# Nine groups' embedding sides ahead of the first gates, and picked rows carried in two parts of a word

### What does this kernel compute?

```python
e = emb[x + offsets]                       # (2048, 24, 32)
z = e.mean(axis=2)
A = relu(relu(z @ se_w1.T) @ se_w2.T)      # gates, 24 -> 3 -> 24
v = e * A[:, :, None]
def _bilinear(t, bl_W, bl_b):              # 276 pairs of fields i < j
    vi, vj = t[:, I_IDX, :], t[:, J_IDX, :]
    p = (jnp.einsum('bpe,pef->bpf', vi, bl_W) + bl_b) * vj
    return p.reshape(t.shape[0], -1)
p = concatenate([_bilinear(e, bl_W, bl_b), _bilinear(v, bl_W, bl_b)], axis=1)
h = bn_relu(p @ w1 + b1, g1, be1)          # 17664 -> 64, batch norm over the 2048 samples
h = bn_relu(h @ w2 + b2, g2, be2)          # 64 -> 32
out = sigmoid((h @ w3 + b3).squeeze(1))
```

### What was edited?

Rows of chunk 0: the upper 16 bits of each word are picked in one PSUM bank as bf16, and the two lower bytes (the higher one times 256, as bf16) in another; ScalarE makes these byte parts and copies the lower bank out as integers, and VectorE joins the banks by a bitwise or. Tables 1 and 3 are loaded from ScalarE's DMA queue. Block 0's embedding side is split into high and low parts before its gates exist and copied into `stack`. The first nine groups are filled, multiplied and contracted in two passes, side 0 around the making of the first gates and side 1 after them. A stack copy starts with the high parts without waiting for the low ones. Matmuls without a use (`warm_up`, more of `keep_awake`) are added, and one copy of the batch statistics is moved ahead of the last chunk's end.

```diff
-ROWS_AT = ((8, 20, 44), (8, 24, 46), (12, 34, 50))
+EARLY = 9
+EARLY_PLACES = 4
+ROWS_AT = ((11, 22, 44), (8, 24, 46), (12, 34, 50))
...
             load_table(0)
             sp.dma_start(gate_down[:].rearrange("p j r -> p (j r)"), down).then_inc(down_in, 16)
-            load_table(1)
             sp.dma_start(w_low, pair_weights).then_inc(w_in, 16)
             sp.dma_start(up_raw, up).then_inc(up_in, 16)
-            for J in range(2, NB):
+            for J in (2, 4, 5):
                 load_table(J)
...
+            def build_early(k):
+                i = early_fields[k]
+                sp.wait_ge(early_low, 1)
+                for q in range(4):
+                    sp.dma_start(stack[q * E:(q + 1) * E, field_at(i, 0)[1], 0, :].bitcast(F32),
+                                 early_parts[i * E:(i + 1) * E, q % 2, :].bitcast(F32)).then_inc(early_in[k], 16)
...
-            for c in range(W_PIECES):
-                spread_weights(c)
+            spread_high(0)
+            spread_low(0)
+            for c in range(1, W_PIECES):
+                spread_high(c)
+            build_early(0)
+            spread_low(1)
             load_mlp_late(0)
+            build_early(1)
+            for c in range(2, W_PIECES):
+                spread_low(c)
+            build_early(2)
+            build_early(3)
             load_mlp_late(1)
...
-                sp.wait_ge(lo_ready, n * NB + I + 1)
...
+                sp.wait_ge(hi_ready, n * NB + I + 1)
+                for q in (0, 2, 1, 3):
+                    if q == 1:
+                        sp.wait_ge(lo_ready, n * NB + I + 1)
+                    if n == 0 and I == 0:   # only side 1 is left to copy
...
+            def early_fill(g):
...
+                nc.tensor.matmul(early_bank(g), pairW[:, tile * PARTS:(tile + 1) * PARTS],
+                                 stack[:, field_at(i, 0)[1], 0, :], start=True, stop=True).then_inc(early_y, 1)
+            def early_contract(g):
+                if g == 0:
+                    pe.wait_ge(mlpW_in[0], 16)
+                pe.wait_ge(early_taken, g + 1)
+                nc.tensor.matmul(acc(0)[0:M1, :], mlpW[:, g, 0, :], early_product(g),
+                                 start=(g == 0), stop=False).then_inc(early_free, 1)
...
-                parts = (upper(tables[J]), upper(rests[J % PART_SLOTS]), lows[J % PART_SLOTS])
+                parts = ((upper_bank, upper(tables[J]), True, True),
+                         (lower_bank, lower[J % PART_SLOTS][:, 0, :], True, False),
+                         (lower_bank, lower[J % PART_SLOTS][:, 1, :], False, True))
...
             gate_hidden(NPAIR - 1, 0)
+            for g in range(4, EARLY):
+                early_contract(g - 4)
+                early_fill(g)
+            early_contract(EARLY - 4)
             pe.wait_ge(up_ready, 2)
-            for k in range(NPAIR):
-                fill_gates(k, k, 0)
-            for k in range(Y_SLOTS):
-                pe.wait_ge(vn_ready, k + 1)
-                fill(steps[k], k)
+            fill_gates(0, 1, 0)
+            early_contract(EARLY - 3)
+            early_contract(EARLY - 2)
+            pe.wait_ge(early_taken, EARLY - 1)
+            fill_gates(1, 2, 0)
+            early_contract(EARLY - 1)
+            fill_gates(2, 0, 0)
+            for g in range(6):
+                late_fill(g)
+            for g in range(3):
+                late_contract(g)
...
-            keep_awake(6)
+            keep_awake(10)
...
         def _(act):
+            act.wait_ge(x_in, 16)
+            for J in (1, 3):
+                nc.scalar.dma_start(table_places(J), table_rows(J)).then_inc(table_in[J], 16)
...
+            def cut_table(J):
+                act.wait_ge(table_in[J], 16)
+                if J >= PART_SLOTS:
+                    act.wait_ge(hot_used, PICK * (J - PART_SLOTS + 1))
+                for to, (k, worth) in enumerate(((1, 256.0), (0, 1.0))):
+                    nc.scalar.activation(lower[J % PART_SLOTS][:, to, :], byte_of(tables[J], k), ACT.Copy, scale=worth
+                                         ).then_inc(parts_ready, 1)
+            def take_lower(J):
+                act.wait_ge(hot_used, PICK * (J + 1))
+                nc.scalar.copy(EV[:, ev_slot(J, 0), 0, :].bitcast(I32), Y[J % 2][:, 1, :]).then_inc(lower_taken, 1)
...
+            take_spread(0)
+            take_spread(1)
+            cut_table(0)
+            for J in range(1, NB):
+                if J == 1:
+                    cut_table(1)
+                take_spread(2 * J)
+                take_spread(2 * J + 1)
+                take_lower(J - 1)
+                if J + 1 < NB:
+                    cut_table(J + 1)
+                if J == 1:
                     act.wait_ge(w_in, 16)
                     nc.scalar.copy(w_high, w_low).then_inc(hi_w, 1)
...
-                nc.vector.tensor_tensor(rest, table, upper(table), ALU.subtract).then_inc(rest_done, 1)
-                dve.wait_ge(rest_done, J + 1)
-                nc.vector.tensor_tensor(lows[J % PART_SLOTS], rest, upper(rest), ALU.subtract).then_inc(parts_ready, 1)
+            def make_whole(J):
+                dve.wait_ge(lower_taken, J + 1)
+                rows_of = EV[:, ev_slot(J, 0), 0, :].bitcast(I32)
+                done = nc.vector.tensor_tensor(rows_of, Y[J % 2][:, 0, :].bitcast(I32), rows_of, ALU.bitwise_or)
+                done.then_inc(row_whole, 1)
...
+            for g in range(3):
+                early_multiply(g)
             sum_hidden(0)
+            for g in range(3, 6):
+                early_multiply(g)
             split_hidden(0)
-            gate_blocks(0, 0, 0)
+            early_multiply(6)
+            first_gate(0)
+            early_multiply(7)
             low(0, 0)
-            for k in range(1, NPAIR):
-                gate_blocks(k, k, 0)
+            early_multiply(8)
+            first_gate(1)
+            dve.wait_ge(early_free, EARLY)
+            gate_blocks(1, 2, 0)
+            gate_blocks(2, 0, 0)
+            for g in range(EARLY):
+                if g == 6:
+                    low(1, 0)
+                late_multiply(g)
```

More of the change, by code:

```diff
@@ L10 @@
 BF16 = mybir.dt.bfloat16
+U8 = mybir.dt.uint8
 ALU = mybir.AluOpType
@@ L180, in full_steps @@
         found = []
-        for g in range(NG):
+        for g in range(0 if n else EARLY, NG):
             found += [("rows", k) for k in range(NPAIR) if ROWS_AT[n][k] == g]
@@ L265, in build @@
         tables = [spare_mlp[:, k * TABLE:(k + 1) * TABLE] for k in range(NB)]
[L266 to L268 removed]
+        lower = [spare_mlp[:, (NB + k) * TABLE:(NB + k + 1) * TABLE].bitcast(BF16).rearrange("p (two n) -> p two n", two=2)
+                 for k in range(PART_SLOTS)]
         hots = [spare_hl[0:VP, k * HOT // 2:(k + 1) * HOT // 2].bitcast(BF16) for k in range(HOT_SLOTS)]
@@ L329, in build @@
         mixed_in = sem("mixed_in")
+        early_high, early_low, early_in = sem("early_high"), sem("early_low"), [sem(f"early_in{k}") for k in range(4)]
+        early_y, early_taken, early_free = sem("early_y"), sem("early_taken"), sem("early_free")
+        first_gated = sem("first_gated")
         y_done, q_done, q_free = sem("y_done"), sem("q_done"), sem("q_free")
@@ L346, in nat_slot, with table_rows, table_places @@
             return ((n - 1) * NB + J) % NAT_BLOCKS
+        def table_rows(J):
+            first = J * FIELDS_PER_BLOCK * vocab
+            return emb[first:first + FIELDS_PER_BLOCK * vocab, :].rearrange(
+                "(f p k) e -> p f (k e)", f=FIELDS_PER_BLOCK, p=VP)
+        def table_places(J):
+            return tables[J].rearrange("p (f k) -> p f k", f=FIELDS_PER_BLOCK)
         mlp_groups = [range(c * NG // MLP_PIECES, (c + 1) * NG // MLP_PIECES) for c in range(MLP_PIECES)]
@@ L426, in mix_blocks @@
                 done = n * len(mixed_groups) + P
-                if done:
+                if not done:
+                    for k in range(4):
+                        sp.wait_ge(early_in[k], 64)
+                else:
                     sp.wait_ge(q_done, (n * NG + mixed_groups[P - 1] if P else (n - 1) * NG + mixed_groups[-1]) + 1)
@@ L527, in fill_products @@
                         pe.wait_ge(stack_in[field_at(i, n)[1]], stack_landed(i, n))
+                        if n == 0 and i in early_fields:
+                            pe.wait_ge(early_in[early_fields.index(i)], 64)
                     if n == 0:
@@ L537, in contract @@
             def contract(g, n):
-                if n == 0 and g in [part.start for part in mlp_groups]:
+                if n == 0 and g in [part.start for part in mlp_groups[1:]]:
                     pe.wait_ge(mlpW_in[[part.start for part in mlp_groups].index(g)], 16)
@@ L548, in contract, with late_fill, late_contract @@
                 mm.then_inc(q_free, 1)
+            def early_fill(g):
+                _, ((i, tile),), _ = groups[g]
+                if g == first_of_field[i]:
+                    pe.wait_ge(early_in[early_fields.index(i)], 64)
```

(142 more changed lines are left out.)

63 lines of the change are left out of this document (36 added, 27 removed).

### Where does the old version spend its time?

One profiled execution on the slowest core, in us unless ns is written; L12 is line 12 of the kernel. 1 busy time (PEld: TensorE's weight loads), 2 busy tenths in 40 slices (PEclk: granted clock), 3 DMA queues, 4 the chain that ended last, 5 costly groups with the idle time before them and its releaser, 6 DMA issues.

```text
span 552.3 us, 6952 instructions
## 1 busy us (share of the span) xinstructions
PE 509.2 (92%) x2506; PEld 215.1 (39%) x2506; DVE 449.7 (81%) x419; ACT 72.6 (13%) x83; POOL 289.3 (52%) x297
## 2 busy tenths in 40 slices
PE   3879739999989999999999899999999999999995
PEld 1323224344433344444434344444444444444442
DVE  4799748779869878878799697978898988999853
ACT  3422310010020011010110012010120200000004
POOL 6877777777777777777777777774000000000000
PEclk9989959999999999999999999999999999999998
DMA  6579969735555776185465944555548663647800
GB/s 144 151 164 206 213 184 275 197 86 141 128 136 128 185 173 157 33 203 118 109 150 126 215 120 113 121 125 127 129 104 196 144 139 74 141 101 163 192 17 1
DMA packets 49295, 77.70 MB, mean 141 GB/s; under 512 B 14514, under 2 KB 22122, under 8 KB 48110
## 3 DMA queue, kind: packets, MB, share of 16 engines
q1 hardware_dynamic: 40046, 72.53, 54.2%
q0 software_dynamic: 9216, 4.74, 5.5%
HBM read 14.30 MB, written 0.01 MB: 26 GB/s over the span
## 4 chain that ended last, share of the span: by engine, by line
PE 73%; DVE 8%; SPq 8%; DMA 7%; ACT 2%; issue 1%; DVEq 0%; ACTq 0%
PE sums L546 41%; PE Y L532 26%; SPq L412 6%; DMA mlpW<-in_emb 3%; DVE HL L810 2%; PE Y L600 2%; DVE Q L859 2%; DMA EV<-EV 2%; DMA stack<-HL 2%; PE sums L510 1%; PE Y L501 1%; SPq L366 1%; PE Y L519 1%; DVE mlpW L797 1%; PE Y L647 1%
## 5 line engine op out<-in xcount | busy, mean ns | idle before, releaser
L859 DVE SCALAR_TENSOR_TENSOR Q<-Y,pair_bias,EV 128x1024 f32<-128x1024 f32 x264 | 324.6, 1278 | 62.8 <-PE Y L532 40.7
L485 POOL DMA_INDIRECT nat<-in_emb,xs x288 | 287.3, 997 | 87.8 <-issue 87.5
L546 PE MATMUL sums<-Q,mlpW 128*64 128x512 f32 x1104 | 258.9, 601 | 0.0
L532 PE MATMUL Y<-stack,pairW 128*128 128x512 f32 x624 | 177.6, 417 | 14.9 <-issue 7.0
L532 PEld LDWEIGHTS Y<-stack,pairW 128*128 128x128 f32 x624 | 108.8, 190 | 115.0 <-issue 71.3
L546 PEld LDWEIGHTS sums<-Q,mlpW 128*64 128x64 f32 x1104 | 70.3, 136 | 139.5 <-issue 127.0
L713 ACT CAST HL<-EV 128x1024 fp32r<-128x1024 f32 x24 | 25.0, 1047 | 167.4 <-DMA stack<-HL 153.6
L600 PE MATMUL Y<-HL,mlpW 125*32 125x512 bf16 x480 | 36.9, 434 | 5.2 <-DVE HL L810 5.1
L810 DVE TENSOR_SCALAR HL<-Q,H 125x2048 bf16<-125x2048 f16 x48 | 32.9, 751 | 0.4 <-PE Y L600 0.3
L686 ACT COPY EV<-Y 128x1024 f32<-128x1024 f32 x12 | 12.2, 1015 | 142.1 <-PE Y L501 109.8
L840 DVE TENSOR_TENSOR HL<-EV,HL 128x1024 fp32r<-128x1024 f32 x24 | 29.2, 1216 | 1.1 <-ACT HL L713 1.1
(11 more groups left out here) (62 smaller groups left out, 93.7 us busy)
## 6 DMA issues: line engine op xcount, KB each, us to landing
stack<-HL SPq DMA_DIRECT2D x368, 128.0 KB
mix<-EV SPq DMA_DIRECT2D x24, 256.0 KB
nat<-in_emb,xs POOLq DMA_INDIRECT x288
mlpW<-in_mlp_weights SPq DMA_DIRECT2D x3, 1088.0 KB, 17.2
EV<-EV SPq DMA_DIRECT2D x24, 128.0 KB, 2.6
mlpW<-in_emb SPq DMA_DIRECT2D x6, 500.0 KB
pairW<-Q SPq DMA_DIRECT2D x8, 320.0 KB, 6.6
pairW<-EV SPq DMA_DIRECT2D x8, 320.0 KB, 12.8
```

Of the source, the lines that this page charges most:

```text
L485: nc.gpsimd.indirect_dma_start(nat[:, nat_slot(J, n), t, r * E:(r + 1) * E], None, emb, bass.IndirectOffsetOnAxis(ap=xs[:, n * TB + t, f:f ...
L532: mm = nc.tensor.matmul(Y[slot][:, s, :], pairW[:, tile * PARTS:(tile + 1) * PARTS], stack[:, field_at(i, n)[1], s, :], start=(k == 0), st ...
L546: mm = nc.tensor.matmul(acc(n)[s * M1:(s + 1) * M1, :], mlpW[:, g, s, :], Q[:, where, s, :], start=(g == 0), stop=(g == NG - 1))
L859: nc.vector.scalar_tensor_tensor(out=Q[:, at % Q_SLOTS, :, :], in0=Y[slot][:], scalar=pair_bias[:, g:g + 1], in1=second, op0=ALU.add, op1= ...
```

### How long did it take before?

| | |
|---|---|
| time, median of 3 runs | 556.38 us (554.96 to 560.16) |
| profiled execution, its own time | 554.1 us |
| its span, granted TensorE clock | 552.3 us, 0.978 of full |
| TensorE busy | 509.2 us, 92% |
| VectorE busy | 449.7 us, 81% |
| ScalarE busy | 72.6 us, 13% |
| GpSimd busy | 289.3 us, 52% |
| chain that ended last | PE 73%, DVE 8%, SP's queue 8%, DMA 7% |
| TensorE busy in 65 to 80 us | 0.91, 2.90 and 0.00 of each 5 us |
| granted clock in 70 to 85 us, per 5 us | 0.51, 0.50, 0.63 |
| TensorE busy in 110 to 150 us | 40.00 of 40 us |
| ScalarE copy of 125x1024 (L666), mean | 1012 ns |

### Did it help?

The edit cost 1.0% of the run time.

| | before | after |
|---|---|---|
| median of 12 runs each | 555.93 us | 562.1 us (558.02 to 567.77) |
| ratio | | 1.0102, 95% interval 1.0074 to 1.0130: slower by 1%, clear of the noise |
| profiled execution, span | 552.3 us | 556.2 us |
| granted clock in the span | 0.978 | 0.997 |
| DVE / ACT busy | 449.7 / 72.6 us | 441.1 / 84.2 us |

The profiled execution of the change is its fastest (558.02 us, clock 0.997; the other eleven ran at 0.985 to 0.993), so the traces differ by 3.9 us where the medians differ by 6.2. The ratio leaves out the change's one execution in the slower state, that of 567.77 us; the medians are over all twelve.

A forecast was written before the change was run, and what follows sets the result against it. The serial chain before TensorE's steady work was taken to bound the kernel, with the swap as limit: landing near 87 instead of 98.9 us gives 11 to 12 us, the end under 1; from 556.4 that leaves about 545, range 538 to 552.

The forecast's parts named there:

- The cuts go to ScalarE, which has room: Row picking: moving two cuts off VectorE saves about 1.8 us a table; picking ends at about 57 us, 8 us earlier.
- The path from there to the first late fill: After picking ends at about 57 us, late fills start near 72 us instead of 80.7.
- Two tables on ScalarE's DMA queue: Table loads: the third table's landing at 25.6 us should come earlier, but little was expected from it.
- This is the limit: Swap before the eleventh group: lands near 87 us instead of 98.9, giving 11 to 12 us.
- the strongest way to the other side: Early steps wait for first contraction weights on a full DMA queue; gates slip 15 us, end near 560; slower by over 1% 0.05.
- One side alone costs TensorE about as much as both: Early contractions: three groups with both sides take 2.8 us, one side about as long, so nine contractions are paid twice.
- The early contractions delayed the gates: Gate chain after picking: early contractions may delay the gates by 1 to 2 us.
- under 1: End of the kernel: it gains under 1 us.

### Why was the prediction wrong?

It forecast 545 us, about 11 won; measured are 6.2 lost (562.1 against 555.93, ratio 1.0102). The main cause is ScalarE's order of work in the picking of chunk 0's rows: with that order changed, and VectorE's join two comparisons later to suit it, the kernel takes 552.35 us instead of 562.1, and the last row is in place at 71.0 instead of 76.4 us.

1. **"The cuts go to ScalarE, which has room", so a table costs 1.8 us less and picking ends near 57 us.** This is the step that failed. The room is there (some 4.6 us of work for each table), but the forecast added durations and did not follow the queue. In the trace ScalarE's instructions start in the order of its program: the copy that lets TensorE make its next spread (the spreading of the samples' names over the partitions) stood behind a copy that could start only when the previous table was picked, and behind a 2.0 us cut. TensorE did two of eight steps, waited, and did six; a table took 8.1 to 10.6 us. The last row was in place at 76.4 us, 11.6 later than before (64.8). The path from there to the first late fill was sized right: 15.2 us, against some 15 forecast. A term was also left out: TensorE's 5.7 us for a table are its eight steps alone, and two spreads of 0.64 us each bring them to 7.0. With the spread copies put first, a table whose pieces follow each other took these 7.0 us, so the 7.9 us of VectorE's work on a table before could fall by 0.9 and not by 1.8.

2. **Two tables on ScalarE's DMA queue were counted as a small help, and their issue at nothing.** Issuing them held ScalarE for 9.2 us, and the first copy of the whole chain ran at 15.7 instead of 5.3 us. With these loads alone moved to ScalarE in the kernel before, it takes 561.87 us, 1.0101 of its time. With them moved back in the change it takes 557.46 us, but by the trace the last row comes only 1.1 us earlier, since the stall of point 1 and a wait for the second table remain; with the order mended as well it comes 13.9 us earlier, at 62.5. So the order and the loads hide each other, and the 11.6 us are the work of both. The Trainium skill, "DMA: Bandwidth & Descriptors", section "Issuing engines are not separate DMA queues", says that issuing from several engines only saves the sequencer's time of initiating, "which is usually small relative to the DMA itself". Here the two issues of 500 KB each took 9.2 us of ScalarE's time, and the first of the two tables had landed 18.6 us after its issue began; in this trace that share is not small.

3. **"This is the limit": the swap (a block's partitions moved by DMA, which the eleventh group waited for before) near 87 us.** In the change the swap was issued at 98.9 us only, and the chain to the eleventh group did not pass through it; late picking set the time. With faster picking the limit lay elsewhere again, in the DMA queues between 40 and 75 us. With loads and order both mended the last row was in place at 62.5 us, but the contraction weights landed at 71.5, and the kernel took 556.17 us. With these weights issued earlier, the stack copies came late, and it took 556.47. With twelve copies of pair weights left out (3.84 MB; later groups then read the first piece's weights) it took 543.72 us. The prediction had named this wait for the contraction weights as the strongest way to the other side, with gates 15 us late and an end near 560 us, and gave 0.05 to a time over 1% slower. That 560 is near the measured 562.1 by luck: in the change picking was so late that the weights were there in time (first early contraction 1.0 us after the last join), and where the wait did arise it was 7 us and the kernel took 556.17.

4. **What held.** One side alone costs TensorE about as much as both: an early contraction took 1.0 us, three groups with both sides 2.8. The early contractions delayed the gates by 2.9 us (their input was split at 82.6 us, the first gate matmul ran at 85.6), against a forecast of 1 to 2. The two passes still paid: from the last row to the eleventh group's contraction it took 33.2 us instead of 38.9, and 33.3 with the DMA wait taken away. The tail won 3.2 us instead of "under 1": the second layer's matmuls took 1.93 us instead of 3.61 (granted clock 1.00 there, against 0.57 before), with ten instead of six matmuls without a use ahead of them, and a square root's table was loaded earlier.

Not settled: half of the gain from ScalarE's order (9.7 us by medians, 4.5 between the profiled executions, which come from opposite ends of the two spreads), and most of the gain from moving the loads back, shows in medians only; the granted clock differs from run to run, and this was not separated. That the change can reach 544 us with its true weights was not shown.

### What carries over to other kernels?

Work moved to an engine with spare time is priced by its place in that engine's order: list what each instruction waits for, and put first what another engine waits for, ahead of copies that can start only later. Before a DMA issue is put on a compute engine, look at what stands behind it: here it cost the kernel before 1%. But moving it away pays only as far as the next limit: with ScalarE's order mended, the kernel took 552.35 us with the loads on ScalarE and 556.17 with them on SyncE, as the early contractions started at 71.5 to 72.0 us either way and, after the longer stand, the first of them ran at half clock. When a stage is made faster, look at what the DMA queues carry meanwhile: here 3.84 MB of copies that nobody had waited for became the limit as soon as the picking ended 14 us earlier.

### What did the runs show of the hardware?

Issuing two loads of 500 KB (500 pieces of 1 KB each) kept ScalarE from its next instruction for 9.22 us in the change and 9.53 us in the kernel before with the same loads. In the change the first issue took 0.56 us and the second 8.62, while SyncE's next three table loads took 19.55 us to issue; in the kernel before, with SyncE the only issuer of table loads, its last four took 19.29 us. The function table's load (1.28 us), which ran at 0.74 us when ScalarE had no issue ahead of it, ran at 14.37 us, after the issues, and so came on the path as well. One fp32 contraction of a single side (128x64 weights, 512 samples) took 1.07 us at a granted clock of 1.00, and 1.97 us at 0.50 after TensorE had stood idle for 7 us.
